# Which rows of x and W_down each partition loads in a role-adapter kernel on one core

### What does this kernel compute?

```python
def ref(role, x, W_down, b_down, W_up, b_up, gamma, beta):
    h = einsum('bsh,bhk->bsk', x, W_down[role]) + b_down[role][:, None, :]
    h = gelu(h, approximate=False)
    u = einsum('bsk,bkh->bsh', h, W_up[role]) + b_up[role][:, None, :]
    y = x + u
    mean = mean(y, axis=-1)
    var = mean(square(y - mean), axis=-1)
    return (y - mean) * rsqrt(var + 1e-5) * gamma[role][:, None, :] + beta[role][:, None, :]
```

### What was edited?

`x_src` and `wd_src` name the source of a part. Before, partition p holds rows 8p to 8p+7 and part n takes rows 8p+2n and 8p+2n+1: 4 KB out of every 16 KB. After, part n is rows 256n to 256n+255, and partition p takes rows 256n+2p and 256n+2p+1. The two halves of the first part (`[:, 0, 0:S]` and `[:, 0, S:CPL*S]`) take 2 KB out of every 4 KB after, 2 KB out of every 16 KB before.

```diff
             def x_src(batch):
-                return xT[batch].rearrange("(p n c) s -> p n (c s)", n=NLOAD, c=CPL)
+                return xT[batch].rearrange("(n p c) s -> p n (c s)", n=NLOAD, c=CPL)
 
             def wd_src(role):
-                return W_down[role].rearrange("(p n c) k -> p n (c k)", n=NLOAD, c=CPL)
+                return W_down[role].rearrange("(n p c) k -> p n (c k)", n=NLOAD, c=CPL)
```

### What did one profiled run look like?

How to read it: one execution, slowest core, us unless ns; L and a number is a source line. 1 busy time by engine, 2 the same in 40 slices (tenths; PEclk the granted TensorE clock), 3 DMA queues, 4 the chain that set the end, 5 groups by cost and what they waited for, 6 DMA issues and landing times.

```text
span 363.3 us, 4947 instructions
## 1 busy us (share of the span) xinstructions
PE 353.4 (97%) x1548; PEld 289.5 (80%) x1548; DVE 288.5 (79%) x296; ACT 185.5 (51%) x295; POOL 40.5 (11%) x73
## 2 busy tenths in 40 slices
PE   6999999999999999999999999999999999999992
PEld 2888888878888888888888888888888888888881
DVE  2897989897896878968798787986789777873476
ACT  4793566762646626564375623656346571615131
POOL 0000221003200112002110021100301002200012
PEclk9999999999999999999999999999999999999997
DMA  7999999989777887789757896696958911570023
GB/s 206 405 390 412 410 411 399 316 298 380 281 258 290 251 327 256 237 302 327 299 196 236 299 357 262 235 362 184 391 166 267 359 58 66 222 258 32 0 115 116
DMA packets 27227, 96.59 MB, mean 266 GB/s; under 512 B 3154, under 2 KB 3410, under 8 KB 27218
## 3 DMA queue, kind: packets, MB, share of 16 engines
q1 hardware_dynamic: 23040, 81.80, 63.2%
q10 hardware_dynamic: 4178, 14.69, 10.2%
HBM read 79.70 MB, written 16.78 MB: 266 GB/s over the span
## 4 chain that ended last, share of the span: by engine, by line
PE 96%; DMA 2%; DVE 1%; SPq 0%; issue 0%; ACT 0%; DVEq 0%
PE up_ps L275 48%; PE down_ps L268 48%; DMA wd_stage<-W_down 1%; DVE h_full L573 0%; DMA roles_sb<-roles 0%; DVE rows L579 0%; DVE up_ps L556 0%; SPq L149 0%; ACT wd_hi L461 0%; SPq L238 0%; DVEq L42 0%; DVE last_mean L566 0%; DVE neg_shift L564 0%; SPq L239 0%; DVEq L555 0%
## 5 line engine op out<-in xcount | busy, mean ns | idle before, releaser
L268 PE MATMUL down_ps<-x_hi,wd_hi 128*128 128x512 f32 x256 | 81.8, 390 | 1.7 <-ACT wd_hi L459 0.9
L268 PE MATMUL down_ps<-x_hi,wd_lo 128*128 128x512 f32 x256 | 81.4, 389 | 0.0
L268 PE MATMUL down_ps<-x_lo,wd_hi 128*128 128x512 f32 x256 | 81.4, 389 | 0.0
L275 PE MATMUL up_ps<-wu_hi,h_hi 128*128 128x512 f32 x256 | 79.6, 389 | 0.1
L275 PE MATMUL up_ps<-wu_hi,h_lo 128*128 128x512 f32 x256 | 79.5, 389 | 0.0
L275 PE MATMUL up_ps<-wu_lo,h_hi 128*128 128x512 f32 x256 | 79.4, 389 | 0.0
L268 PEld LDWEIGHTS down_ps<-x_hi,wd_hi 128*128 128x128 f32 x256 | 47.9, 188 | 12.5 <-issue 2.6
L275 PEld LDWEIGHTS up_ps<-wu_hi,h_hi 128*128 128x128 f32 x256 | 47.9, 188 | 10.5 <-issue 0.5
L275 PEld LDWEIGHTS up_ps<-wu_lo,h_hi 128*128 128x128 f32 x256 | 48.1, 188 | 10.0
L268 PEld LDWEIGHTS down_ps<-x_lo,wd_hi 128*128 128x128 f32 x256 | 48.0, 188 | 10.0
L275 PEld LDWEIGHTS up_ps<-wu_hi,h_lo 128*128 128x128 f32 x256 | 48.0, 188 | 10.0
(11 more groups left out here) (46 smaller groups left out, 253.3 us busy)
## 6 DMA issues: line engine op xcount, KB each, us to landing
wu_stage<-W_up SPq DMA_DIRECT2D x32, 512.0 KB, 7.3
rows<-x SPq DMA_DIRECT2D x32, 512.0 KB, 4.1
x_stage<-xT SPq DMA_DIRECT2D x31, 512.0 KB, 8.4
wd_stage<-W_down SPq DMA_DIRECT2D x31, 512.0 KB, 8.8
out<-rows ACTq DMA_DIRECT2D x28, 512.0 KB, 4.7
b_up_row<-b_up SPq DMA_DIRECT2D x8, 512.0 KB, 3.6
gamma_row<-gamma SPq DMA_DIRECT2D x8, 512.0 KB, 6.4
beta_row<-beta SPq DMA_DIRECT2D x8, 512.0 KB, 7.3
```

Source lines behind the costliest of these rows:

```text
L268: return pe.matmul(down_ps[:, kc, :], wd_part[:, n, c * K + kc * P:c * K + (kc + 1) * P], x_part[:, n, c * S:(c + 1) * S], start=start, st ...
L275: mm = pe.matmul(up_ps[:, t % 2, half], h_part[:, kc, t * P:(t + 1) * P], wu_part[:, kc, half], start=(kc == 0 and h_part is h_hi and wu_p ...
```

### How long did it take before?

| what | before |
|---|---|
| time, median of 3 runs (lowest to highest) | 365.76 us (365.07 to 366.26) |
| time of the profiled execution | 365.14 us |
| its span in the profile | 363.3 us |
| TensorE busy (PE), share of the span | 353.4 us, 97% |
| TensorE weight loads (PEld) | 289.5 us, 80% |
| VectorE busy (DVE) | 288.5 us, 79% |
| ScalarE busy (ACT) | 185.5 us, 51% |
| mean data rate over the span | 266 GB/s |
| x_stage parts, issue to landing (median of 31) | 8.4 us |
| wd_stage parts, issue to landing (median of 31) | 8.8 us |
| wu_stage parts, issue to landing (median of 32) | 7.3 us |

### What happened to the run time?

New time over old: 0.9962, so close to no change.

The changed kernel takes 364.15 us (median of 23 runs, 363.90 to 366.98); the kernel before took 365.27 us in the 23 runs beside it (364.18 to 369.44). The ratio is 0.9962, 95% interval 0.9945 to 0.9978: 0.38% faster, about 1.4 us by the ratio (1.1 us between the medians). The forecast was 365.7 us, no change that could be told, with a range of 364.8 to 366.6 us.

The account below looks back on a forecast made before the run. The prediction took TensorE to bound the kernel, with nothing but matmuls on the chain of waits from 8.50 to 356.4 us. Its sum was 365.76 + 0 in the batches - 0.1 in the start = 365.7 us, range 364.8 to 366.6.

Parts of the forecast that it names:

- 0 in the batches: Steady part: matmuls wait for no load, x and W_down being requested about one batch ahead; change 0 us.
- the pace of full parts: Start, queue full: strided and one-piece 512 KB parts both arrive 1.28 to 1.29 us apart, so layout sets no pace.
- -0.1 in the start: Start of batch 0: first transfers shift by a tenth or two of a us at most, counted as -0.1 us.
- chance of 0.08 for faster: Whole kernel: chance 0.08 that the changed kernel is faster by over 0.3%.
- The way to faster: Start: half parts land 1.2 us sooner, TensorE's gaps ahead of 8.50 us close, 364.5 us; faster by over 0.3%: 0.08.
- The way to slower: Start: neighbouring addresses collide, eight parts take 15% more, some 1.3 us shows, 367.1 us; slower: chance 0.07.

### Why was the prediction wrong?

The main cause: the half parts that open batch 0 (256 KB each, two of x and two of W_down) land sooner, and TensorE waits for the two of W_down. With the new order in part 0 of the first batch alone, and every other load strided, the kernel took 364.15 us against 365.89 us, ratio 0.9965 (0.9943 to 0.9987), as good as the whole change. With the new order in batches 1 to 7 alone the ratio was 1.0006 (0.9981 to 1.0031). One rival is left: in the first of these two runs parts 1 to 3 of batch 0, which share the queue, were read at a pitch of 12 KB instead of 16 KB, so how much of the sooner landing comes from the halves' own order is not separated.

- That TensorE bounds the kernel and runs without a stop from the start on was right: 21.76 us for each 96 matmuls, before and after, but for one group near 75 us that lost 0.4 us in the kernel before and in one of the two profiles of the changed one. What moves the start of that run moves the end.
- "0 in the batches" was right within the noise. The transfers of the later batches did get quicker (x parts 8.4 to 7.2 us from issue to landing), and with the new order in those batches alone no gain showed, in an interval that reaches 0.2% down.
- That the pace of full parts is the same in either layout was right too: 1.28 to 1.29 us per 512 KB before, 1.27 to 1.28 us after. From 8.5 to 24 us the loads ran at 401 to 406 GB/s in the three profiles with the old order in batch 0 and at 408 to 412 GB/s in the five with the new one, 3% apart at most.
- The step that failed is "-0.1 in the start", the claim that "the first transfers" shift "by a tenth or two of a us at most". It carried the pace of 4 KB runs in a full queue over to the first transfers, which are 2 KB runs in a queue that is just filling. There each half is awaited on its own, until its last packet is in. The last W_down half took 4.3 us (kernel before), 4.4 us (old order in batch 0 alone) and 6.2 us (old order, longer warm-up) to land. In the new order it took 3.7, 3.4, 3.3 and 3.7 us in four profiles, and 4.7 us in the fifth, which was the changed kernel's slowest run. So four of the five profiles show the sooner landing, and the fifth, 0.4 us later than the kernel before, does not. In place of 0.1 us the term measured about 1.3 to 1.4 us in the time (365.42 against 364.11 us over runs without a fallen clock; 0.38% of 365.3 us).
- The chance of 0.08 for faster was small, and the range ended at 364.8 us. The way to faster that the prediction named, half parts landing 1.2 us sooner for 364.5 us, is what happened in kind: the second half of W_down landed 0.6 to 1.0 us sooner in those four profiles, and the time was 364.15 us. The trace of the kernel before showed TensorE waiting 0.88 us for the first and 0.81 us for the second of those halves, and that was the place to doubt.
- The way to slower had a sum that doesn't come out. It made the loads of the start 15% slower, 1.5 us over eight parts, and took 1.3 us of that as visible. By its own terms the later parts have 1.2 us of slack and show 0.3 us, and the two parts in halves, with none, delay by 2 x 1.28 x 0.15 = 0.4 us; that gives about 366.2 us and not 367.1. No run went that way.
- The prediction did not speak of the clock. In one profile TensorE idled 1.86 us after its warm-up, waiting for a late first half, and its clock then fell to half, at a price of about 1.7 us (0.11 of the clock over 15.5 us). 11 of 52 runs of the kernel before have a mean clock of 0.992 or less, 1 of 32 of the changed one. That all of those 11 lost it in the same way is likely and not shown, as none of them was profiled. They include the old order's six longest runs, up to 368.3 us in those 52, but they don't make its median: with four more warm-up matmuls none of 12 runs had a fallen clock, and the old order still took 365.86 us against 364.20 us.

Not tried: why the new addresses land sooner. The packets of 2 KB take 84 ns in the median in every profile; over the 512 packets of the half parts their mean is 109 to 119 ns in the three with the old order in batch 0 and 91 to 103 ns in the five with the new one, and 17 to 32 of them take over 300 ns against 3 to 12. So fewer are slow. Whether that comes from the pitch (16 KB from one partition's row to the next against 4 KB), or from the stretch of memory that a transfer covers, no run separates. The Trainium skill, "DMA: Bandwidth & Descriptors", section "Latency and other measured facts", reports that a row pitch at a large power of two (2 MiB and more) lowers a copy's rate, and infers collisions on memory channels. At the pitches of this case the rate of a full queue changed by 3% at most (401 to 412 GB/s, above), so no run here shows that rule at work.

### What carries over to other kernels?

In a kernel that one engine bounds without a stop, the loads that it waits for at the start are priced nearly one to one, until something else holds the start (here the warm-up matmuls, at 6.48 us in one profile), and loads that land before they are needed at nothing: look up which two or three transfers they are and judge a change of layout on them alone. The pace of the full queue, the same in both orders here, said nothing of how soon one early transfer of 256 KB was complete (3.3 to 6.2 us). Where a profile is one draw among runs that spread by 2 us, take the size from the times and only the place from the profile.

### What did the runs show of the hardware?

- TensorE's clock came up at different times in the start. The 12 warm-up matmuls, the same code started at 1.18 us in each, ended at 5.64 us in the kernel before, at 6.33 us in the changed one's first profile and at 6.48 us with the new order in batch 0 alone, where they, not the data, then held back the first real matmul. They start 427 ns apart at first; in the kernel before the last ones are 216 ns apart, in the other two all keep the slow spacing. The column of the granted clock reads 1.00 there in all three, so in this stretch the spacing has to be read and not the column.
- An idle time of 1.86 us behind the warm-up was followed by a fall of the clock in one profile, one of 1.88 us behind four real matmuls (old order, 16 warm-ups) by none: no stretch of that profile up to 350 us shows a clock below 1.00. The granted clock (third column from the right) of the first of them, in stretches of the kernel after:

```profile
8.50:13.00 4.50, 4.50 (x14) 3.57 (x13) 3.62 (x3) 3.30 (x4) 0.00 (x0) 0.62 1.02 410
13.00:13.50 0.50, 0.50 (x3) 0.39 (x3) 0.46 (x2) 0.27 (x2) 0.00 (x0) 1.00 1.04 426
```

- Strided loads go with slower transfers beside them: the stores of normed rows took 4.5 to 4.8 us to land (median) in the four profiles with the old order in batches 1 to 7, and 3.2 to 3.8 us in the four with the new one, off the path in all.
